# Stores of gate tiles, h and rounded output weights begun on ScalarE's queue instead of SyncE's

**Profiler page.** One profiled execution on the slowest core, in us unless ns is written; L12 is line 12 of the kernel. 1 busy time (PEld: TensorE's weight loads), 2 busy tenths in 40 slices (PEclk: granted clock), 3 DMA queues, 4 the chain that ended last, 5 costly groups with the idle time before them and its releaser, 6 DMA issues.

```text
span 3304.8 us, 32894 instructions; the slowest of 8 cores (3276.6 to 3304.8 us)
## 1 busy us (share of the span) xinstructions
PE 3001.7 (91%) x13352; PEld 1398.6 (42%) x13516; DVE 1260.8 (38%) x977; ACT 1115.2 (34%) x867; POOL 73.8 (2%) x20
## 2 busy tenths in 40 slices
PE   7889687778799999999998989999689999999997
PEld 4555333333344444444443444444334444444443
DVE  3444311121244444444444545545460712604301
ACT  3666544444344444444433434345100010100101
POOL 0000000000000000000000000000111011020100
PEclk7787798898899999999999999999789999999998
DMA  7999566666577777777789999999663744736621
GB/s 220 320 321 313 200 245 244 250 231 249 184 246 253 254 241 255 254 241 255 236 213 245 240 249 240 256 238 228 224 228 122 247 166 164 269 128 214 219 77 64
DMA packets 142661, 746.94 MB, mean 226 GB/s; under 512 B 12336, under 2 KB 29040, under 8 KB 61936
## 3 DMA queue, kind: packets, MB, share of 16 engines
q1 hardware_dynamic: 142512, 744.85, 70.2%
HBM read 598.00 MB, written 146.80 MB: 225 GB/s over the span
## 4 chain that ended last, share of the span: by engine, by line
PE 61%; DMA 24%; DVE 5%; issue 4%; ACT 3%; SPq 2%; DVEq 1%; ACTq 0%
PE pA L592 16%; PE pB L592 15%; PE pB L626 13%; PE pA L626 13%; DMA sg_scr<-sg 7%; DMA os<-ow 6%; DMA sg<-sg_scr 4%; DMA wst<-gw 4%; PE pA L529 1%; PE pA L525 1%; DVE wq L766 1%; DMA oq_scr<-oqb 1%; SPq L363 1%; ACT junk L933 1%; DVE oqb L775 1%
## 5 line engine op out<-in xcount | busy, mean ns | idle before, releaser
L592 PE MATMUL pA<-X,wq 128*128 128x512 bf16 x4015 | 915.7, 387 | 83.9 <-DVE sg L817 51.4
L592 PE MATMUL pB<-X,wq 128*128 128x512 bf16 x4013 | 907.0, 384 | 57.4 <-DVE sg L817 35.9
L592 PEld LDWEIGHTS pA<-X,wq 128*128 128x128 bf16 x4096 | 405.8, 99 | 586.0 <-issue 122.6
L592 PEld LDWEIGHTS pB<-X,wq 128*128 128x128 bf16 x4096 | 403.6, 99 | 553.0 <-issue 83.8
L626 PE MATMUL pA<-owb,hq 128*128 128x512 fp8e4 x2048 | 448.4, 382 | 27.5 <-DVE hq L870 27.5
L626 PE MATMUL pB<-owb,hq 128*128 128x512 fp8e4 x2048 | 443.3, 379 | 0.0
L1025 ACT ACTIVATE junk<-zb,cols 128x2048 bf16<-128x2048 f32 x16 | 31.8, 1990 | 902.1 <-DVE cols L896 902.1
L626 PEld LDWEIGHTS pA<-owb,hq 128*128 128x128 bf16 x2048 | 201.3, 98 | 273.4 <-issue 35.0
L626 PEld LDWEIGHTS pB<-owb,hq 128*128 128x128 bf16 x2048 | 200.3, 98 | 241.7
L977 ACT ACTIVATE os<-os,cols 128x2048 int32<-128x2048 f32 x64 | 128.1, 2002 | 405.3 <-DMA os<-ow 405.1
L960 ACT ACTIVATE wst<-wst,cols 128x2048 int32<-128x2048 f32 x128 | 254.1, 1987 | 17.8 <-DVEq L747 17.8
(11 more groups left out here) (99 smaller groups left out, 1296.1 us busy)
## 6 DMA issues: line engine op xcount, KB each, us to landing
os<-ow SPq DMA_DIRECT2D x128, 1024.0 KB, 9.7
wst<-gw SPq DMA_DIRECT2D x124, 1024.0 KB, 10.6
wst<-vw SPq DMA_DIRECT2D x64, 1024.0 KB, 7.3
h_scr<-hb SPq DMA_DIRECT2D x64, 1024.0 KB, 13.8
hs<-h_scr SPq DMA_DIRECT2D x64, 1024.0 KB, 8.3
owb<-oq_scr SPq DMA_DIRECT2D x64, 1024.0 KB, 4.9
os<-vw SPq DMA_DIRECT2D x32, 1024.0 KB, 10.3
hb<-vw SPq DMA_DIRECT2D x32, 1024.0 KB, 10.6
```

Of the source, the lines that this page charges most:

```text
L592: mm = e.matmul(ps[:, n * 512:(n + 1) * 512], wq[j % NWQ][:, k, :], X[:, k, n * 512:(n + 1) * 512], start=(k == 0), stop=(k == NK - 1))
```

**Starting point.**

| | before |
|---|---|
| time, median of 3 runs | 3300.76 us (3295.41 to 3311.42) |
| profiled execution, its time | 3306.29 us |
| its span, slowest core | 3304.8 us (cores 3276.6 to 3304.8) |
| TensorE busy | 3001.7 us, 91% |
| VectorE busy | 1260.8 us, 38% |
| ScalarE busy | 1115.2 us, 34% |
| DMA moved | 746.94 MB, mean 226 GB/s |
| DMA issues of 1 MB `sg_scr<-sg`, median to landing, in 400 to 860 us | 14.0 us (23 issues) |

**Task.**

```python
# x: (4, 4096, 2048) float32
state = butterfly(u @ W_b_rank @ W_b_state, A_factors)   # 256 states, rank 64
x = layernorm(x + state @ W_c_rank @ W_c_model + D_vec * u)

def bit_linear(x, w, b):          # ternary weights, 8-bit rows
    scale_x = 127.0 / clip(max(abs(x), axis=-1), 1e-5, None)
    x_dq = clip(round(x * scale_x), -128, 127) / scale_x
    gamma_w = clip(mean(abs(w)), 1e-5, None)
    w_dq = clip(round(w / gamma_w), -1, 1) * gamma_w
    return x_dq @ w_dq.T + b

gate = silu(bit_linear(x, gate_w, gate_b))     # hidden 8192
val = bit_linear(x, val_w, val_b)
x = layernorm(x + bit_linear(gate * val, out_w, out_b))
```

**Change tried.** The three store helpers move from SyncE's program to ScalarE's. A gate tile's store is begun right behind its Silu, the store of h as soon as VectorE has written it, and the store of a pair of rounded output weight tiles at the end of the loop turn behind the one that rounded the second. Waits and semaphores are the same, and the bytes too; the pair's store describes them as bfloat16.

```diff
 sp(e):
-        def store_oq(b): ...
-        def store_h(v): ...
-        def store_sg(i): ...
         for j in range(NJ):
             if j + 7 < NJ:
                 load_w(j + 7)
...
             for n in OW_AT[j + 1]:
                 load_os(n)
-            if 1 <= j <= NA:
-                store_sg(j - 1)
-            if j >= NA and JOBS[j - 1][0] == V_:
-                store_h(v_due)
-                v_due += 1
             if j >= NA and JOBS[j][0] == G_ and JOBS[j][1] < 2 * NA:
                 load_sg(JOBS[j][1] - NA)
-            for n in OW_AT[j - 1] if j else ():
-                if n > NH and n % 2 == 1:
-                    store_oq(oq_due)
-                    oq_due += 1
-        while oq_due < NH // 2:
-            store_oq(oq_due)
-            oq_due += 1
-        store_h(NH - 1)
 act(e):
+        def store_oq(b):
+            e.wait_ge(v_oq, 2 * b + 2)
+            r = (b % 8) * 2
+            e.dma_start(
+                oq_scr[:, b // 8, :, r:r + 2, :].rearrange("n p k d -> p n (k d)").bitcast(BF16),
+                oqb[b % 2][:, :, :, :].rearrange("p n k d -> p n (k d)").bitcast(BF16)
+            ).then_inc(st_oq[b % 2], 16)
+        def store_h(v):
+            e.wait_ge(v_h, v + 1)
+            e.dma_start(h_scr[VORDER[v], :, :], hb[v % 2][:, :]
+                        ).then_inc(st_h[v % 2], 16)
+        def store_sg(i):
+            e.wait_ge(a_silu, i + 1)
+            e.dma_start(sg_scr[i, :, :], sg[i % 2][:, :]
+                        ).then_inc(st_sg[i % 2], 16)
...
                 e.activation(sg[b][:, :], sg[b][:, :], AF.Silu,
                              bias=gbc[:, i:i + 1], scale=col(C_TG)
                              ).then_inc(a_silu, 1)
+                if i < NA:
+                    store_sg(i)
             else:
-                e.wait_ge(v_h, v + 1)
+                store_h(v)
                 if v >= 1:
                     e.wait_ge(v_max, v)
                 e.activation(habs[:, :], hb[v % 2][:, :], AF.Abs
                              ).then_inc(a_habs, 1)
                 v += 1
+            for n in OW_AT[j - 1] if j else ():
+                if n > NH and n % 2 == 1:
+                    store_oq((n - NH) // 2)
+        for n in OW_AT[NJ - 1]:
+            if n > NH and n % 2 == 1:
+                store_oq((n - NH) // 2)
```

More of the change, by code:

```diff
@@ L344, in load_os @@
                         ).then_inc(d_os[n % 2], 16)
[L346 to L355, removed]
-            e.wait_ge(v_h, v + 1)
-            e.dma_start(h_scr[VORDER[v], :, :], hb[v % 2][:, :]
-                        ).then_inc(st_h[v % 2], 16)
         def load_vs(q):
@@ L364, in load_vs @@
                         ).then_inc(d_vs[q % 4], 16)
[L366 to L369, removed]
         def load_sg(k):
@@ L387, in sp @@
             load_w(j)
-        oq_due, v_due = 0, 0
         for j in range(NJ):
```

**Estimate beforehand.** The prediction took one-by-one gate stores, begun late on the sync queue, to hold the gate stage. From 3300.8 us it took 90 us there and 5 us in the output weights' stage: about 3205 us, range 3180 to 3245.

**Outcome.**

| | before | after |
|---|---|---|
| median of all runs | 3306.09 us (4 runs, 3295.41 to 3408.66) | 3245.09 us (4 runs, 3168.12 to 3594.71) |
| ratio | 1 | 0.96 (0.9541 to 0.9658) |
| profiled execution, its time and span | 3306.29, 3304.8 us | 3168.12, 3166.6 us |
| job 0 to job 25 | 478.7 us | 374.9 us |
| job 25 to job 78 | 739.3 us | 736.7 us |

The ratio leaves out the run of 3408.66 us before and two of the four after, in which one die shows a granted clock of 0.82 or 0.91. By the ratio the change is worth 132 us of the 3300.76 us before, and the kernel takes about 3169 us. The last four lines are worked out from the starts of TensorE's matmuls in the two profiled executions, medians of the eight cores. Jobs 25 and 78 are the ones ahead of which TensorE sums up the totals of the value and the output weights, and the stretches are cut at the starts of these sums.

What follows compares the result with a forecast made beforehand.

Steps and rivals of the forecast that it cites:

- the main mechanism: Gate stage, 380 to 857 us: stores run one by one, about 20 us a job; beginning them on ScalarE opens the loop.
- the gain in the stage of the output weights: Stage at 1700 to 2200 us: some 58 us lost, DMA engines at 0.94, so a gain of only 5 us.
- opening that loop: Gate stage: each store follows its own Silu, eviction need not wait; stage at about 385 us, some 90 us gained.
- stores begun earlier mostly compete with the loads: Output weights' stage, 1700 to 2200 us: with DMA engines at 0.94, earlier stores bring only 5 us.
- 58 us lost by TensorE: Output weights' stage, 1700 to 2200 us: 2,004 matmuls would need 442 us of the 500.
- TensorE's 344 us of matmuls: Gate stage: 1,560 matmuls at 4.53 per us need 344 us, 13.8 us a job over 25 jobs.
- a wait of 22.3 us for the value total: End of the gate stage: TensorE's wait for the value total, 22.3 us, expected to stay after the change.
- 396 us for the stage's bytes: Gate stage: 116 MB need 396 us at the opening's 294 GB/s, 320 us if the share of 0.67 went to 1.
- The feared slower end: Gate stage: stores beside loads lengthen landings, ScalarE waits, a job takes 2 us longer, about 3350 us; slower chance 0.03.
- The last stage untouched: Last stage of the kernel: the change was expected to leave its time as it was.
- the late term: Output weights' stage, 1700 to 2200 us: the 5 us of gain put into the forecast sum.

**Why the prediction was wrong.**

The prediction said 3205 us in a range of 3180 to 3245. By the ratio of 0.96 the kernel takes about 3169 us, below the range. The direction and the main mechanism were right; one term of the sum, the gain in the stage of the output weights, was far too small.

- **The gate stage was read rightly.** The prediction saw that each parked gate tile's store was begun only after the sync queue had been through a weight load, whose wait ends behind the next eviction, and through the value loads, so that stores ran one by one at about 20 us a job; it put 90 us on opening that loop. With the gate stores alone moved to ScalarE the kernel took 0.9708 of the time before (0.969 to 0.9725), 96 us, and the gate stretch fell to 378.5 us, from 478.7 us in the trace of the kernel before. A finished gate tile had lain 20.1 us before its store began; after the change it was 0.08 us. This is the main cause of the outcome: about 96 of the 132 us.
- **It is the place in the program, not the queue.** With the gate store left on SyncE and only put ahead of the weight load, the ratio was 0.9694 (0.9673 to 0.9715), the same gain with one queue. The Trainium skill, "DMA: Bandwidth & Descriptors", section "Issuing engines are not separate DMA queues", says that transfers begun on different engines run on the same 16 DMA engines and interleave. By that rule a second queue adds no bandwidth, and the run agrees: 312 GB/s in the gate stage with one queue, 318 GB/s with two.
- **The step that failed: "stores begun earlier mostly compete with the loads. I put 5 us on it."** In the stage of the output weights, from 1700 to 2200 us, the prediction saw 58 us lost by TensorE, but took the DMA share of 0.94 there as a limit. The store of the rounded output weights alone, moved to ScalarE, gave 0.9897 (0.9881 to 0.9913), 34 us, and h's store alone 0.9977 (0.9959 to 0.9995), 8 us. The DMA engines had some room: with the output weights' store moved the same 500 us carried 251 GB/s instead of 240. What the prediction left out is who waited for the store: VectorE did, 106.8 us between 1590 and 2150 us. The store was begun 10.5 us ahead of the moment when its buffer was wanted and took about 20 us to land; with all three stores on ScalarE it was begun 21.0 us ahead, landed in about 15, and 2.7 us of waits were left. Moved ahead within SyncE's program, it left no wait at all and gave 0.9915 (0.9887 to 0.9944).
- **The size of the gate stage was near, its floor partly misread.** The prediction expected 385 us; it had named TensorE's 344 us of matmuls, a wait of 22.3 us for the value total that "stays", and 396 us for the stage's bytes at the 294 GB/s of the opening. The stage took 375 us: the mix of loads and stores ran at 318 GB/s. The wait stayed at 21.2 us, but it was not fixed: with only half of each gate tile stored, the stage took 356 us and that wait fell to 8.6 us. Bytes set the stage now, with TensorE's 344 us close below.
- **The feared slower end did not come.** The prediction's strongest way to a slower kernel was that stores beside loads lengthen every landing, ScalarE waits longer for value tiles, and a job takes 2 us more. Value tiles did land later, after 16.0 to 17.1 us instead of 10.4 to 10.5, but ScalarE's waits for them in the gate stage fell from 178 to 125 us in total, and a job fell from 19.1 to 15.0 us on average (478.7 and 374.9 over 25).
- **"The last stage untouched" was off by 6 us.** The part behind the last job's matmuls grew from 957.0 to 963.3 us. With the output weights' store on ScalarE its last pair is begun 16 us later than before, behind ScalarE's work on the last h tile, and SyncE's first load of the last stage, which waits for that store, 5 us later.

The parts add up: the three stores moved one at a time gave 96 + 34 + 8 = 138 us, against 132 us for the whole change (113 to 152 by its interval). A sum with the late term at that size would have been 3300.8 - 90 - 42 = 3169 us. That it meets the measured time so closely is partly chance: in the traces the gate stage gave 104 us and not 90, the late stage 35 and not 42, and the end lost 6.

Open: with only the gate stores moved, the late stretch (from job 78 to the last job) was 764 to 766 us, on ScalarE and ahead on SyncE alike, and 748 us on the same chip with only h's stores moved. Whether an earlier gate stage costs the late one some of its time until the output weights' store is moved too was not tried; the kernel before takes 3325.73 us on that chip, 25 us more than the time it is compared with above, so its late stretch may be longer than 750.5 us there in any case.

**What to carry to other kernels.**

On a queue that works in program order, ask of every store what it stands behind: here a store whose data had been ready for 20 us stood behind a load that was itself waiting, and putting it ahead of that load gave 3% with or without a second queue. Do not read a high DMA share as a limit: here 0.94 stood beside a gain of 34 us from one store begun earlier. Look for who waits for which landing, and compare the room from the start of a transfer to the moment its buffer is wanted with the time that it takes to land. Where the room was the shorter one, 10.5 against 20 us, starting the transfer earlier paid; in the gate stage it paid although the value tiles beside it landed 6 us later.

**What the runs showed of the hardware that was not expected.**

The DMA engines of one core held 312 to 318 GB/s through the gate stage with loads and 1 MB stores mixed, at a DMA share of 0.96; the opening stage had 294 GB/s at 0.91. In the stage of the output weights, where 13,238 of 27,133 packets are under 2 KB, a share of 0.97 went with only 251 GB/s. And the granted clock followed the gaps: after the change it was 1.00, the higher of TensorE's two levels (2.4 GHz), while TensorE was busy throughout up to 620 us, and 0.83 on average from 700 to 740 us, where it was busy for 21.4 of 40 us. Over the gate stretch it was 0.96 instead of 0.90, and the 1,600 matmuls of its 25 jobs kept TensorE busy for 348 us instead of 375 (medians of the six cores with all matmul records). So some 27 us of the 104 us came from matmuls running at the higher level for longer.
